# Moving the stores of h to ScalarE's queue, later loads for the output pass, and other places for the feed-forward buffers

**Profiler page.** How to read it: one execution, slowest core, us unless ns; L and a number is a source line. 1 busy time by engine, 2 the same in 40 slices (tenths; PEclk the granted TensorE clock), 3 DMA queues, 4 the chain that set the end, 5 groups by cost and what they waited for, 6 DMA issues and landing times.

```text
span 2958.2 us, 40093 instructions; the slowest of 8 cores (2941.8 to 2958.2 us)
## 1 busy us (share of the span) xinstructions
PE 2881.9 (97%) x13770; PEld 1377.1 (47%) x13770; DVE 1529.7 (52%) x2237; ACT 892.2 (30%) x1131; POOL 562.1 (19%) x458
## 2 busy tenths in 40 slices
PE   6999999999999999999999999999999999999999
PEld 2444445555545444444444444444344444444444
DVE  5665545333303332656465646564233457777776
ACT  2232211010023333434344434443222323333332
POOL 0110122122112112222232222222122211111111
PEclk9999999999999999999999999999999999999999
DMA  7887778777935658676877787777643464444443
GB/s 196 229 230 206 213 213 240 202 204 189 223 140 176 204 176 279 188 201 196 254 207 212 200 245 214 205 200 214 197 119 121 133 214 142 143 143 143 142 143 114
DMA packets 406951, 562.65 MB, mean 190 GB/s; under 512 B 150336, under 2 KB 300368, under 8 KB 405856
## 3 DMA queue, kind: packets, MB, share of 16 engines
q1 hardware_dynamic: 386912, 490.81, 55.1%
q0 software_dynamic: 19552, 69.28, 9.0%
q10 hardware_dynamic: 288, 0.01, 0.0%
HBM read 348.73 MB, written 196.62 MB: 184 GB/s over the span
## 4 chain that ended last, share of the span: by engine, by line
PE 80%; DMA 8%; DVE 5%; issue 3%; SPq 2%; ACT 2%; DVEq 0%; POOL 0%; ACTq 0%; POOLq 0%
PE pb L258 80%; DMA hb<-s_g 2%; DMA yT<-yhl 1%; DVE hr L1094 1%; SPq L85 1%; DMA s_g<-hf 1%; DMA stage<-Wv 1%; DVE hsum L1080 1%; DMA nx<-s_n 1%; DMA wb<-wd 1%; DVE acc L366 0%; DMA wkst<-Wk 0%; ACT t L330 0%; SPq L341 0%; DMA s_wd<-wb 0%
## 5 line engine op out<-in xcount | busy, mean ns | idle before, releaser
L258 PE MATMUL pb<-nx,ring 128*128 128x512 bf16 x5376 | 1176.2, 380 | 12.7 <-DMA nx<-s_n 5.6
L258 PEld LDWEIGHTS pb<-nx,ring 128*128 128x128 bf16 x5376 | 526.0, 98 | 636.5 <-issue 21.8
L258 PE MATMUL pb<-w,xt 128*128 128x512 bf16 x3072 | 678.0, 382 | 31.7 <-DMA xt<-hl 31.7
L258 PE MATMUL pb<-wdn,hr 128*128 128x512 bf16 x2688 | 583.8, 380 | 6.4 <-DMA wdn<-s_wd 4.9
L258 PEld LDWEIGHTS pb<-w,xt 128*128 128x128 bf16 x3072 | 302.7, 99 | 393.7 <-issue 44.9
L258 PEld LDWEIGHTS pb<-wdn,hr 128*128 128x128 bf16 x2688 | 263.3, 98 | 326.8 <-issue 12.8
L1017 POOL TENSOR_TENSOR ps<-ps 128x512 f32<-128x512 f32 x112 | 167.2, 1493 | 950.5 <-ACT ps L1016 950.5
L258 PE MATMUL pb<-xt,w 128*128 128x512 bf16 x1536 | 335.6, 379 | 0.1
L1020 POOL TENSOR_TENSOR ps<-ps 128x512 f32<-128x512 f32 x112 | 158.3, 1414 | 390.6 <-ACT ps L1019 374.0
L258 PEld LDWEIGHTS pb<-xt,w 128*128 128x128 bf16 x1536 | 150.2, 98 | 176.0 <-issue 0.3
L1088 ACT CAST hr<-hsum 128x1536 bf16<-128x1536 f32 x80 | 117.8, 1472 | 346.3 <-DVE hsum L1080 346.3
(11 more groups left out here) (98 smaller groups left out, 2137.8 us busy)
## 6 DMA issues: line engine op xcount, KB each, us to landing
ring<-s_wgu SPq DMA_DIRECT2D x96, 896.0 KB, 5.9
s_g<-hf SPq DMA_DIRECT2D x192, 256.0 KB, 7.2
hb<-s_g SPq DMA_DIRECT2D x64, 768.0 KB, 6.5
x<-x SPq DMA_DIRECT2D x64, 512.0 KB, 6.8
xt<-s_xT SPq DMA_DIRECT2D x64, 512.0 KB, 7.9
nx<-s_n SPq DMA_DIRECT2D x28, 1024.0 KB, 15.1
s_wgu<-wb SPq DMA_DIRECT2D x24, 896.0 KB, 5.5
s_xT<-xt POOLq DMA_DIRECT2D x32, 512.0 KB, 4.6
```

The costliest lines, as they stand in the source:

```text
L258: return P.op("tensor", lambda e: e.matmul(out, lhsT, rhs, start=start, stop=stop, skip_group_check=True), *after, signal=signal)
```

**Starting point.**

| | before |
|---|---|
| median of three runs | 2965.32 us (2959.83 to 2972.04) |
| profiled execution, its time | 2959.74 us |
| its span (slowest core; the cores lie between 2941.8 and 2958.2) | 2958.2 us |
| TensorE matmuls busy | 2881.9 us (97%) |
| VectorE / ScalarE / GpSimd busy | 52% / 30% / 19% |
| granted TensorE clock, slowest core | 0.993 of full speed |
| block boundary before the last block | about 2067 us |
| first matmul of the output pass | 2362.36 us |

**Reference program.**

```python
# layer 1: x = x + attn(layernorm(x)), D = 1024, 16 heads of 64
xn = layernorm(layernorm(x)) * g + b
q, k, v = xn @ Wq.T + bq, xn @ Wk.T + bk, xn @ Wv.T + bv
q = softmax(q, over the 64 of a head)
k = softmax(k, over the tokens)
attn = einsum('bnhd,bnhl->bhdl', k, v)
x = x + layernorm(x) + einsum('bnhd,bhdl->bnhl', q, attn)
# layer 2: feed-forward, hidden size 3072, int weights / 127
xn = layernorm(x)
h = silu(xn @ w_gate.T / 127) * (xn @ w_up.T / 127)
x = x + xn + h @ w_down.T / 127
```

**Patch.** The store of a tile of h is issued by ScalarE ("scalar") instead of SyncE, and not at the first chance in the next unit but behind its third product (m == 6). In the last block, the loads of hb and of the first down tile are issued at the fourth pair instead of the first. The buffers nx4 to nx6, ring0, ring1 and wdn1 to wdn3 lie elsewhere, so that wdn1 takes the place of ring0 and ring1 and is loaded at the start of the last pair; wdn2, wdn3 and wdn4 follow behind the second, third and fifth product of the last unit. The fifth sum of h is made at the end of the last pair instead of within it.

```diff
@@ -224,8 +224,8 @@
     qs = A("qs", [128, 3, 512], F32, 192.5)
 
     nx = [A(f"nx{i}", [128, 4, 2, 4, 128], BF16, kb) for i, kb in
-          enumerate((160.5, 168.5, 176.5, 184.5, 84.5, 92.5, 100.5, 66.5, 74.5, 128.5))]
-    ring = [A(f"ring{i}", [128, 7, 4, 128], BF16, kb) for i, kb in enumerate((108.5, 198.5, 52.5, 59.5))]
+          enumerate((160.5, 168.5, 176.5, 184.5, 98.5, 106.5, 198.5, 66.5, 74.5, 128.5))]
+    ring = [A(f"ring{i}", [128, 7, 4, 128], BF16, kb) for i, kb in enumerate((84.5, 91.5, 52.5, 59.5))]
     hf = A("hf", [128, 4, 512], F32, 136.5)
     ps = A("ps", [128, 2, 3, 512], F32, 144.5)
     gt = [A(f"gt{i}", [128, 512], F32, kb) for i, kb in enumerate((124.5, 126.5, 156.5, 158.5))]
@@ -235,7 +235,7 @@
     hring = [A(f"hr{i}", [128, NPAIR, 2, 128], BF16, kb)
              for i, kb in enumerate((8, 116.5, 128.5, 74.5, 198.5, 108.5, 66.5))]
     wdn = [A(f"wdn{i}", [128, NPAIR, 512], BF16, kb)
-           for i, kb in enumerate((40.5, 168.5, 180.5, 84.5, 96.5, 52.5, 136.5))]
+           for i, kb in enumerate((40.5, 84.5, 168.5, 180.5, 96.5, 52.5, 136.5))]
     h1 = [A(f"h1{i}", [128, D], F32, kb) for i, kb in enumerate((80.5, 124.5))]
     ost = [A(f"ost{i}", [128, 512], F32, kb) for i, kb in enumerate((134.5, 166.5, 156.5, 158.5))]
 
@@ -1047,7 +1047,7 @@
     lastmm = [None]
 
     def store_hidden(b, p, q, tok):
-        gstore[(b, q)] = P.dma("sync", f"hf{q}", s_g[4 * b:4 * b + 4, q, :, p, :].transpose([1, 0, 2]),
+        gstore[(b, q)] = P.dma("scalar", f"hf{q}", s_g[4 * b:4 * b + 4, q, :, p, :].transpose([1, 0, 2]),
                                hf[:, q, :].rearrange("p (j t) -> p j t", t=128), tok)
         hffree[q] = [gstore[(b, q)]]
 
@@ -1111,10 +1111,11 @@
             for i, x in ((0, None), (1, None), (2, 9), (3, 8)):
                 hrfree[i] = [yend, [] if x is None else nxfree[x]]
             hsfree = [[qfree], nxfree[0]]
-            for x in hblock:
-                load_hb(0, x)
-            load_down(0, yend)
         for p in range(NPAIR):
+            if b == NSB - 1 and p == 3:
+                for x in hblock:
+                    load_hb(0, x)
+                load_down(0, yend)
             n = (b * NPAIR + p) * 2
             gtok = {}
             htok = {}
@@ -1137,7 +1138,7 @@
 
             def step(m, t):
                 lastmm[0] = t
-                while pending and m != 7:
+                while pending and m == 6:
                     pending.pop(0)()
                 if fill:
                     fill()
@@ -1146,16 +1147,18 @@
                     nxfree[(7 * b + k) % 10] = [t]
                     if 3 <= k + 3 < 7 and b + 1 < NSB:
                         load_nx(b + 1, k + 3)
-                    if b == NSB - 1 and k in (1, 2, 4, 5):
-                        load_down({1: 1, 2: 2, 4: 3, 5: 4}[k], nxfree[(7 * b + k - 1) % 10],
-                                  nxfree[(7 * b + k) % 10])
+                    if b == NSB - 1 and k in (1, 2, 4):
+                        load_down({1: 2, 2: 3, 4: 4}[k], nxfree[(7 * b + k - 1) % 10],
+                                  nxfree[(7 * b + k) % 10], rfree[1])
                 if p == NPAIR - 1 and step.u == 0 and k < 3 and b + 1 < NSB:
                     load_nx(b + 1, k)
-                if b == NSB - 1 and step.u == 1 and p >= NPAIR - 5 and k in (2, 5):
-                    n = p - (NPAIR - 5)
-                    if n == 4:
-                        hrfree[4] = rfree[1]
-                    (hidden_total if k == 2 else hidden_rest)(n)
+                if b == NSB - 1 and p == NPAIR - 1 and step.u == 0 and k == 0:
+                    load_down(1, rfree[0], rfree[1])
+                if b == NSB - 1 and step.u == 1 and NPAIR - 5 <= p < NPAIR - 1 and k in (2, 5):
+                    (hidden_total if k == 2 else hidden_rest)(p - (NPAIR - 5))
+                if b == NSB - 1 and step.u == 1 and p == NPAIR - 1 and k == 6:
+                    hrfree[4] = nxfree[6]
+                    hidden_total(4)
 
 
             for u, use in enumerate((silu, gated)):
@@ -1171,7 +1174,7 @@
     while pending:
         pending.pop(0)()
     hend = [lastmm[0], hffree, gtfree, psfree]
-    hrfree[5] = [rfree[0]]
+    hrfree[5] = [nxfree[5]]
     hrfree[6] = [nxfree[7]]
 
 
@@ -1186,7 +1189,9 @@
             h1ld[(j, h)] = P.dma("sync", f"h1{h}", h1[h], s_h[c * 128:(c + 1) * 128, :], hstore[c], h1free[h])
 
     load_h1(0)
+    hidden_rest(4)
     hidden_total(5)
+
     def store_out(q, c, ws, m):
         o = P.dma("sync", f"out{q}", out_hbm[c * 128:(c + 1) * 128, ws], ost[q], m)
         ofree[q] = [o]
```

**After the run.** The kernel needs nearly the same time, 0.31% more.

The changed kernel took 2977.09 us (median of 21 runs) against 2969.03 us of the kernel before in the same comparison: a ratio of 1.0031, interval 1.0015 to 1.0046. It is slower, by about 9 us by that ratio; 2957 had been forecast, 2944 to 2972, counted from the 2965.32 us of the first three runs of the kernel before. In some executions the cores of one die run several per cent longer at a lower granted clock; the ratio uses the others alone, and where a profile caught this, the times of its blocks are read from the cores of the other die.

A forecast was written before the change was run, and what follows sets the result against it. TensorE was taken to bound the kernel. From 2965.32 us, 9.8 us less for two waits, against 1 to 2 us of ScalarE delays, gave 2957 us, between 2944 and 2972.

The forecast's parts named there:

- 2.9 us are free, and the stores just fit: Between two PSUM copies on ScalarE, starts 3.46 us apart: four stores at 492 ns, about 2.0 us, fit in 2.9 us.
- the sentence on the slower side: ScalarE's queue holds up store issue; TensorE waits several tenths of a microsecond in most of 48 pairs: about 2982 us, chance 0.09.
- 1 to 2 us in all: In the other blocks, where ScalarE and VectorE also do attention work, a few pairs held up: 1 to 2 us lost.
- Both waits that were to go: TensorE's waits for VectorE freeing a PSUM bank and for a down-weight tile, 4.9 us each on the slowest core.
- The one of 4.9 us at the start of the last block, for VectorE: Loads ahead of stores on SyncE delay VectorE through buffer hf; moved stores and later loads should remove 4.9 us.
- The one for the fifth down tile, 4.9 us: Last stores delay h1 loads and then wdn5; earlier stores and wdn1 a pair earlier should remove most of 4.9 us.
- Earlier stores: At the end of the last block, together with an earlier wdn1, to remove most of the 4.9 us down-weight wait.
- The forecast of 9.8 us from these two places: Summed gain from the VectorE wait at the last block's start and the down-weight wait, 4.9 us each.

**Why the prediction was wrong.**

**The main cause.** The stores of h were moved to ScalarE's instruction stream, and a store's issue is held up there while a burst of loads goes through. In the last block four stores took 12.44 us to issue, just after 4.6 MB of loads had been issued by SyncE; the copy that empties a PSUM bank stood behind them, and TensorE waited 6.52 us for it on the slowest core, 4.7 to 6.6 on all. Shorter waits of the same kind stand where the seven tiles of nx are loaded for the next block (0.6 to 3.1 us each on the slowest core). With the stores put back on SyncE and nothing else undone the kernel took 0.9909 of the time before (0.9886 to 0.9933) instead of 1.0031, and the wait for that copy was gone from the blocks; the store move alone, on the kernel before, took 1.0035. So the slower time is the price of the queue; the rest of the change, with the stores' later place, is a gain of about 0.9%.

**The step that failed: "2.9 us are free, and the stores just fit".** The prediction set the issue of four stores, 2.0 us, against the 2.9 us that ScalarE is idle between two of its copies. It took the median issue of a store, 492 ns, four times. The maximum of 9.8 us stood in the same row, and it was used only in the sentence on the slower side, as something that strikes most of the 48 pairs for tenths of a microsecond. It strikes few pairs, 5 to 8 waits a core, the long ones for microseconds: 11.1 us in the median core where "1 to 2 us in all" had been estimated for ScalarE's delays. The long issues of the kernel before were seen and put down to SyncE's queue being full of loads ahead of the stores; but on a queue of its own, where no loads stood ahead, the issue took about as long: 12.44 us for four stores on ScalarE, 13.48 us with the stores put back on SyncE behind the same loads, where TensorE waited for none of it. When one tile of hb was loaded per pair instead of all in one pair, four stores took 3.0 to 3.8 us and the 6.5 us wait was gone, with stores still on ScalarE.

The Trainium skill, "DMA: Bandwidth & Descriptors", section "Issuing engines are not separate DMA queues", says that transfers started by ScalarE, SyncE or GpSimd run on the same 16 DMA engines and interleave, and that issuing from several engines saves only sequencer time, "usually small relative to the DMA itself". The trace fits the first half: on core 7 SyncE's queue took 55.1% of the time of the 16 DMA engines from 2150 to 2185 us, and ScalarE's 10.0%. The second half holds for the median store (0.50 us of issue, 5.3 us from issue to landing) but not behind the burst, where four stores took 12.44 us to issue and 19.0 us each, in the median, to land.

**What the prediction left out.** Attention work of the next block runs between the products of the blocks, and its DMA transposes are issued by SyncE; the prediction did not ask what the stores do to them. The place of the stores decides whether they run ahead of a transpose. In three blocks it decides this for two transposes each. On core 7 these six were used 7.5 to 9.3 us after their issue in the changed kernel, with the stores just ahead of them, 5.9 to 8.6 us with the stores on SyncE at their old place, ahead of them in the same queue, and 4.5 to 6.2 us with the stores behind them in SyncE's queue. TensorE's waits for the attention's VectorE step behind the transposes were 6.8 us in the median core before, 11.1 in the changed kernel, 0 with the stores on SyncE behind the third product, 7.1 with the stores on SyncE at their old place, and 3.2 with the stores on ScalarE one product later (where 5.6 us of new waits came in elsewhere in the attention work). The move behind the third product was thus worth about 13 us as long as SyncE issued the stores (blocks of 1210.2 us against 1223.4, of which 7.1 are these waits), and moving them to ScalarE gave it all away, since there they no longer wait for the transpose.

**What the long waits cost beyond themselves.** After a wait of 4.14 us the granted clock of TensorE was 0.65 over the next 4.9 us, that is partly at the lower of its two levels, and 96 matmuls that otherwise take 20.88 us took 22.57. Putting the stores on ScalarE lengthened the blocks by 32.4 us (1242.6 against 1210.2), of which 23.6 us are the differences of the medians for three waits: 11.1 for ScalarE's copy, 11.1 behind the transposes and 1.4 for a VectorE step in the products. Nearly all of the rest is longer busy time for the same matmuls: TensorE was busy 1213.8 us in the blocks of the median core, against 1204.7 with the stores on SyncE, at a granted clock of 0.99 on most cores against 1.00.

**What was right.** Both waits that were to go went. The one of 4.9 us at the start of the last block, for VectorE, fell from 5.1 to 1.4 us over the blocks of the median core; with the later loads and the new buffer places kept and the stores on SyncE at their old place it was gone as well, so the stores did not have to move for it. The one for the fifth down tile, 4.9 us, is gone from the slowest core, but only there had it been so long: it was 0.8 to 4.9 us by core, and the output pass fell from 584.5 to 581.4 us in the median core. Earlier stores, which the prediction counted on here, did not bring this: with the store move alone the wait stayed (0.5 to 3.4 us by core) and the pass took 586.0 us. The forecast of 9.8 us from these two places was thus right for the slowest core and is 6.8 us in the median one; the loss on the other side had the wrong size and missed one mechanism.

**What to carry to other kernels.**

Before a transfer is put on an engine that also does work on the critical path, look at the longest issue in the row, not at the median, and at what is loaded when it occurs: four stores that took 13.48 us to issue cost TensorE nothing on SyncE, and on ScalarE 12.44 us held up the copy behind them. Where loads come in bursts, spread them or keep stores off the engines that empty PSUM. In one queue the order is a tool: a store placed behind an urgent transfer stays out of its way, and that order is lost when the store moves to another queue.

**What the runs showed of the hardware.**

A queue of its own did not shorten the issue of a store: four stores of 256 KB took 12.44 us on ScalarE's queue behind 4.6 MB of loads on SyncE's, 12.35 us when they stood one product later, and 13.48 us on SyncE behind the same loads; SyncE's own issue of the 1.5 MB down tile, which began 0.12 us after that of the first store on ScalarE, took 0.77 us. Which resource holds the store back wasn't tried; the store writes pieces of 512 bytes in HBM, the down tile reads long rows.

The clock after a wait, core 7 of the changed kernel (window, TensorE busy, granted clock, DMA share, GB/s), with a stretch without waits in the fourth line:

```profile
1623.00:1627.10 4.10, 0.01 (x1) 1.00 0.02 4
1627.10:1632.00 4.90, 4.85 (x17) 0.65 0.24 82
1632.00:1636.00 4.00, 4.00 (x20) 1.00 0.96 305
1557.00:1578.00 21.00, 21.00 (x101) 1.00 0.62 186
...
2172.50:2179.00 6.50, 6.42 (x19) 0.61 0.99 335
2179.00:2185.00 6.00, 6.00 (x30) 1.00 0.24 97
```

After idling for about 4.1 us and for 6.5 us TensorE stands at 0.65 and 0.61 of full speed in the next stretch, partly at the lower of its two levels (1.2 and 2.4 GHz), and is at 1.00 again behind it. The first line also holds the end of a late transpose, used at 1625.01 us: from 1623 to 1625 us the DMA engines moved 8 GB/s and were busy 0.04 of the time, so bandwidth was not what its last microseconds waited for. What they waited for is not shown.
